# Inputs asked for behind the first load, and copies of keys and values split over two steps

**Trace summary.** The page is one execution under the profiler, slowest core; times in us unless marked ns, Lnnn a source line. Parts: engine busy times, 40 slices in busy tenths (PEclk is TensorE's granted clock), DMA queues, the critical chain, the costliest instruction groups (busy, mean ns, idle before and its releaser), DMA issues.

```text
span 291.7 us, 5936 instructions
## 1 busy us (share of the span) xinstructions
PE 266.9 (91%) x2196; PEld 129.1 (44%) x2197; DVE 234.0 (80%) x523; ACT 189.2 (65%) x371; POOL 98.0 (34%) x150
## 2 busy tenths in 40 slices
PE   8778998994999998999999899999999799998984
PEld 4445654421333332332433333333434576657773
DVE  3757896994699999999999999999312969886694
ACT  2592346893689888889888878988885422123512
POOL 5362111010559860310524619631840010203130
PEclk9999999997799999999999999999999999999999
DMA  7987990286502102101211101100000000000002
GB/s 245 225 253 237 324 283 5 76 253 182 182 3 59 54 5 56 58 9 50 57 29 30 55 19 41 57 3 2 4 0 2 0 0 3 0 1 0 2 0 72
DMA packets 18103, 21.40 MB, mean 73 GB/s; under 512 B 1974, under 2 KB 16890, under 8 KB 17534
## 3 DMA queue, kind: packets, MB, share of 16 engines
q1 hardware_dynamic: 18076, 21.04, 24.3%
HBM read 10.88 MB, written 6.82 MB: 61 GB/s over the span
## 4 chain that ended last, share of the span: by engine, by line
PE 55%; DVE 31%; ACT 6%; DMA 3%; issue 3%; SPq 1%; POOL 1%; DVEq 0%; ACTq 0%
DVE mneg L781 20%; PE ps L1211 16%; PE ps L1166 12%; PE ps L1188 3%; PE ps L1115 3%; PE ps L1363 2%; DVE x_sb L886 2%; PE ps L1122 2%; ACT parts L597 2%; PE ps L1066 2%; PE ps L1374 2%; PE ps L1223 2%; DMA qk_gq<-parts 1%; PE ps L1304 1%; PE ps L1390 1%
## 5 line engine op out<-in xcount | busy, mean ns | idle before, releaser
L781 DVE TENSOR_REDUCE mneg<-ps 128x1 f32<-128x512 f32 x256 | 159.2, 680 | 16.4 <-PE ps L1176 8.5
L597 ACT ACTIVATE parts<-ps 128x512 f32<-128x512 f32 x256 | 134.0, 592 | 30.1 <-PE ps L1198 18.4
L1166 PE MATMUL ps<-stk 60*128 60x512 bf16 x256 | 80.7, 387 | 10.2 <-DMA stk<-mrow 4.0
L1188 PE MATMUL ps<-stk 63*128 63x512 bf16 x256 | 84.4, 388 | 1.7 <-ACT parts L597 0.7
L1211 PE MATMUL ps<-parts,vb 128*32 128x512 f32 x512 | 69.2, 614 | 0.3 <-ACT oev L588 0.2
L1166 PEld LDWEIGHTS ps<-stk 60*128 60x128 bf16 x256 | 20.0, 93 | 77.1 <-DVE mneg L781 49.1
L378 POOL CAST mprt<-mneg 128x16 bf16<-128x16 f32 x16 | 3.4, 211 | 100.3 <-DVE mneg L781 76.5
L1198 PE MATMUL ps<-cb 64*128 64x64 bf16 (+1 forms) x256 | 29.4, 198 | 0.0
L1176 PE MATMUL ps<-cb 64*128 64x64 bf16 (+1 forms) x256 | 28.1, 196 | 0.0
L1188 PEld LDWEIGHTS ps<-stk 63*128 63x128 bf16 x256 | 21.1, 93 | 13.2 <-ACT parts L597 8.2
L1176 PEld LDWEIGHTS ps<-cb 64*128 64x128 bf16 x256 | 20.9, 95 | 10.8 <-issue 0.3
(11 more groups left out here) (161 smaller groups left out, 361.0 us busy)
## 6 DMA issues: line engine op xcount, KB each, us to landing
kv<-kv SPq DMA_DIRECT2D x2, 896.0 KB
stk<-qk_gk SPq DMA_DIRECT2D x16, 96.0 KB, 2.3
stk<-qk_gq SPq DMA_DIRECT2D x16, 96.0 KB, 2.3
stk<-qk_sk SPq DMA_DIRECT2D x16, 96.0 KB, 2.2
stk<-qk_sq SPq DMA_DIRECT2D x16, 96.0 KB, 2.3
stk<-mrow SPq DMA_DIRECT2D x64, 3.0 KB
kv<-kv SPq DMA_DIRECT2D x2, 512.0 KB
wc<-pk_c SPq DMA_DIRECT2D x1, 1024.0 KB, 5.4
```

The source lines that it names most:

```text
L597: act.activation(a_buf[:, (4 * n + kt) % A_BUFS, h, :], bank(st_bank(n, kt, pos)), ACT.Exp) \
L781: dve.tensor_reduce(mneg[:, step % 2, r:r + 1], bank(s_bank(step, r)), AX.X, ALU.max, negate=True) \
L1166: ins = pe.matmul(dst, stk[at:at + MROW, u, 1, pair, P * q:P * (q + 1)], stk[at:at + MROW, u, 0, pair, :], start=True, stop=u % 2 == 1)
L1188: ins = pe.matmul(bank(st_bank(step, kt, pos)), stk[at:at + MROW + PARTS, u, 0, pair, P * kt:P * (kt + 1)], stk[at:at + MROW + PARTS, u, 1 ...
```

**Starting point.**

| what | value |
|---|---|
| time, median of 3 runs | 293.46 us |
| profiled execution: its time, its span | 294.11 us, 291.7 us |
| TensorE (PE) busy | 266.9 us (91% of the span) |
| VectorE (DVE) busy | 234.0 us (80%) |
| ScalarE (ACT) busy | 189.2 us (65%) |
| GpSimd (POOL) busy | 98.0 us (34%) |
| row maxima, L781, 256 reductions | 159.2 us, 680 ns each |
| token products, L1115, 64 matmuls (4 to a product) | 17.6 us |
| share of the chain that ended last | PE 55%, DVE 31%, ACT 6%, DMA 3% |
| DMA packets | 18103, 21.40 MB |

**Reference program.**

```python
nx = _ln(x, ln1_g, ln1_b) * (1 + sc_m[:, None, :]) + sh_m[:, None, :]
o1 = _mha(nx, grid_wq, grid_wk, grid_wv, grid_wo, gb)   # bias -|i - j|
o2 = _mha(nx, reg_wq, reg_wk, reg_wv, reg_wo, rb)       # own token and its two neighbours
o3 = _mha(nx, ent_wq, ent_wk, ent_wv, ent_wo, eb)       # own token and its partner (pairs)
o4 = _mha(nx, sem_wq, sem_wk, sem_wv, sem_wo, sb)       # no bias
gate = jax.nn.softmax(jnp.concatenate([o1, o2, o3, o4], axis=-1) @ fus_wg + fus_bg, axis=-1)
fused = (gate[..., 0:1] * o1 + gate[..., 1:2] * o2 + gate[..., 2:3] * o3 + gate[..., 3:4] * o4) @ fus_wo
x = x + g_m[:, None, :] * fused
nx2 = _ln(x, ln2_g, ln2_b) * (1 + sc_f[:, None, :]) + sh_f[:, None, :]
x = x + g_f[:, None, :] * (silu(nx2 @ ffn_w1) * (nx2 @ ffn_w3) @ ffn_w2)
# then a block with linear attention, 16 heads of 8, and the output
```

**Change tried.** Inputs: of the weights `wb`, the last 512 columns (256 KB), three of the four units' constant rows of the stack (2 x 192 KB), and the rows `rw` (128 KB) are asked for after the first load of the stack and not at the start; the write `part_out(2, 0)` (384 KB) comes behind that load too. Token product 3 is made before the lead and not in it. Copies: `neighbours` takes a side, 0 for keys or 1 for values; ten copies of keys are issued in step 0 where all were, and ten copies of values in step 1, between the load and the rows of maxima for step 3. Each of the twenty carries half the bytes. The load of the later weights into `wc` (1 MB) moves from step 1 to step 3.

```diff
--- before.py
+++ after.py
@@ -44,7 +44,7 @@
 LOC_SOFT = 4
 LOC_LATE = 1
 WO_AT, FOLD_AT, MT_AT = 4, 6, 11
-LEAD = (None, 3, 4, 5, None, 6, None, 7, 8, 9, 10, 11, 12, 13, 14, 15)
+LEAD = (None, 4, 5, 6, None, 7, None, None, 8, 9, 10, 11, 12, 13, 14, 15)
 TOKENS = 2 * NT
 
 
...
@@ -231,13 +231,18 @@
             sp.dma_start(pa[:, 0:A_GW], pk_a[:, 0:A_GW]).then_inc(sm["pa_in"], 16)
             sp.dma_start(wb[:, 0:512], pk_b[:, 0:512]).then_inc(sm["wqk_in"], 16)
             sp.dma_start(x_sb[:, QT:NT, :], xs[1]).then_inc(sm["x1_in"], 16)
-            sp.dma_start(wb[:, 512:1536], pk_b[:, 512:1536]).then_inc(sm["wb_in"], 16)
+            sp.dma_start(wb[:, 512:1024], pk_b[:, 512:1024]).then_inc(sm["wb_in"], 16)
+            stk_r = stk[:, :, :, :, :].rearrange("r a b c d -> r (a b c d)")
+            one = 2 * (G // 2) * S
+
+            def stack_rows(c0, c1, done):
+
+                for half in range(2):
+                    sp.dma_start(stk_r[HALF * half + DATA:HALF * (half + 1), c0:c1], stk_c[:, c0:c1]).then_inc(done, 16)
+
+            stack_rows(0, one, sm["cst0_in"])
             sp.dma_start(cb[:, :], cst_bf).then_inc(sm["cb_in"], 16)
             sp.dma_start(pa[:, A_GW:A_END], pk_a[:, A_GW:A_END]).then_inc(sm["pg_in"], 16)
-            sp.dma_start(rw[:, R_G:R_BQ], rows[:, R_G:R_BQ]).then_inc(sm["rg_in"], 16)
-            stk_r = stk[:, :, :, :, :].rearrange("r a b c d -> r (a b c d)")
-            for half in range(2):
-                sp.dma_start(stk_r[HALF * half + DATA:HALF * (half + 1), :], stk_c).then_inc(sm["cst_in"], 16)
 
             def part_out(i, k):
 
@@ -274,33 +279,34 @@
                     sp.dma_start(stk[at:at + PARTS, u, 1, h // 2, :],
                                  mrow[PARTS * h:PARTS * (h + 1), u % 2, :]).then_inc(m_done[u][h // 2], 16)
 
-            def neighbours():
-
-
-                sp.wait_ge(sm["tok_act"], 3 * NT)
+            def neighbours(side, done):
+
+
                 for slot, to, at, edge, tile_to, tile_at in ((0, 1, 0, 0, 1, 0), (2, 0, 1, P - 1, 0, 1)):
                     far = P - 1 - edge
                     end = (NT - 1) * (edge > 0)
-                    for dst, src in ((kv[to:to + BULK, slot], kv[at:at + BULK, 1]),
-                                     (kv[to + BULK:to + P - 1, slot], kv[at + BULK:at + P - 1, 1]),
-                                     (kv[edge:edge + 1, slot, :, tile_to:tile_to + NT - 1],
-                                      kv[far:far + 1, 1, :, tile_at:tile_at + NT - 1]),
-                                     (kv[edge:edge + 1, slot, :, end], kv[edge:edge + 1, 1, :, end])):
-                        sp.dma_start(dst, src).then_inc(sm["kv_moved"], 16)
+                    for dst, src in ((kv[to:to + BULK, slot, side], kv[at:at + BULK, 1, side]),
+                                     (kv[to + BULK:to + P - 1, slot, side], kv[at + BULK:at + P - 1, 1, side]),
+                                     (kv[edge:edge + 1, slot, side, tile_to:tile_to + NT - 1],
+                                      kv[far:far + 1, 1, side, tile_at:tile_at + NT - 1]),
+                                     (kv[edge:edge + 1, slot, side, end], kv[edge:edge + 1, 1, side, end])):
+                        sp.dma_start(dst, src).then_inc(done, 16)
                 for par in range(2):
-                    sp.dma_start(kv[par::2, 4], kv[1 - par::2, 3]).then_inc(sm["kv_moved"], 16)
+                    sp.dma_start(kv[par::2, 4, side], kv[1 - par::2, 3, side]).then_inc(done, 16)
 
             for k in range(PARTS):
                 part_out(0, k)
                 part_out(1, k)
-            part_out(2, 0)
             sp.wait_ge(qk_out[0][0], OUTS)
             load(0, 0)
-            sp.dma_start(wc[:, 0:W_W1], pk_c[:, 0:W_W1]).then_inc(sm["wo_in"], 16)
-            part_out(3, 0)
-            for k in range(1, PARTS):
+            sp.dma_start(rw[:, R_G:R_BQ], rows[:, R_G:R_BQ]).then_inc(sm["rg_in"], 16)
+            for k in range(PARTS):
                 part_out(2, k)
                 part_out(3, k)
+                if k == 0:
+                    sp.dma_start(wc[:, 0:W_W1], pk_c[:, 0:W_W1]).then_inc(sm["wo_in"], 16)
+            stack_rows(one, 4 * one, sm["cst_in"])
+            sp.dma_start(wb[:, 1024:1536], pk_b[:, 1024:1536]).then_inc(sm["wb2_in"], 16)
             sp.wait_ge(qk_out[1][0], OUTS)
             load(1, 0)
             sp.dma_start(rw[:, R_BQ:R_END], rows[:, R_BQ:R_END]).then_inc(sm["rw_in"], 16)
@@ -316,12 +322,15 @@
                 if n + 1 < STEPS:
                     max_rows(n + 1)
                 if n == 0:
-                    neighbours()
-                elif n == 1:
-                    sp.dma_start(wc[:, W_W1:W_END], pk_c[:, W_W1:W_END]).then_inc(sm["wc_in"], 16)
+                    sp.wait_ge(sm["tok_act"], 3 * NT)
+                    neighbours(0, sm["kv_moved"])
                 if n + 4 < STEPS:
                     sp.wait_ge(sm["a_free"], 2 + 4 * (n + 1))
                     load(n % 4, (n + 4) // 2)
+                if n == 1:
+                    neighbours(1, sm["kv_values"])
+                elif n == 3:
+                    sp.dma_start(wc[:, W_W1:W_END], pk_c[:, W_W1:W_END]).then_inc(sm["wc_in"], 16)
 
             for pair in range(NT // 2):
                 sp.wait_ge(sm["o_ready"], pair + 1)
@@ -433,6 +442,7 @@
                                      ALU.subtract).then_inc(sm["loc_soft"], 1)
                 elif n == LOC_SOFT + 2:
                     gp.wait_ge(sm["loc_exp"], 1)
+                    gp.wait_ge(sm["kv_values"], 16 * 10)
                     link(gp.tensor_tensor(lsm[:, :, :], l5[:, 0:4:3, :], l5[:, 1:5:3, :], ALU.add))
                     gp.tensor_tensor(lsm[:, 0, :], lsm[:, 0, :], l5[:, 2, :], ALU.add).then_inc(sm["loc_sum"], 1)
                     local_weights(0)
@@ -569,6 +579,7 @@
             part1(7)
             token(1)
             token(2)
+            token(3)
             part2(6)
             part2(7)
             for i, j in enumerate(LEAD):
@@ -1104,6 +1115,8 @@
 
                 dst = bank(token_bank(j))
                 t = j % NT
+                if j == NT:
+                    pe.wait_ge(sm["wb2_in"], 16)
                 if j == 0:
                     pe.wait_ge(sm["ga_ready"], 1)
                 elif 3 <= j < 5:
@@ -1134,6 +1147,7 @@
                 qk_product(i)
             token_product(1)
             token_product(2)
+            token_product(3)
             pe.wait_ge(sm["cb_in"], 16)
 
             def wo_transposes():
@@ -1235,12 +1249,14 @@
                                        mprt[:, step % 2, q].rearrange("p h c -> p (h c)"), ident_b)
                 ins.then_inc(sm["mt_ready"], 1)
 
-            pe.wait_ge(sm["cst_in"], 32)
+            pe.wait_ge(sm["cst0_in"], 32)
             def lead_pair(i):
 
                 n, r = i // 8, 2 * i % 16
                 if r == 0:
                     pe.wait_ge(load_done[n], LOADS)
+                    if n == 1:
+                        pe.wait_ge(sm["cst_in"], 32)
                 if i == 1:
                     pe.wait_ge(sm["tok_act"], token_done(3))
                 score(n, r)
```

More of the change, by code:

```diff
@@ L197, in token_done @@
             return 2 * min(j, NT) + max(j - NT, 0)
-        names = """warm_in warmed x0_in x1_in pa_in pg_in wqk_in wb_in wo_in wc_in rg_in rw_in cb_in cst_in grid0_out sem0_out
-          grid1_out sem1_out kv_moved out_done dve_chain act_chain gp_chain tanh_c siluT silb_ready ada_mm gr_mm ga_ready gr_ready var1 rstd1 xh1_ready xT1
+        names = """warm_in warmed x0_in x1_in pa_in pg_in wqk_in wb_in wb2_in cst0_in wo_in wc_in rg_in rw_in cb_in cst_in grid0_out sem0_out
+          grid1_out sem1_out kv_moved out_done dve_chain act_chain gp_chain kv_values tanh_c siluT silb_ready ada_mm gr_mm ga_ready gr_ready var1 rstd1 xh1_ready xT1
           nx_ready qk_mm part1 resid1 part2 part3 tok_mm tok_act ones_set
```

**Predicted.** It took the stack's writes and loads to bound the first scores, and later the sync engine's queue, once, in step 1. Sum: 293.5 - 2.0 - 6.0 + 4.0 = 289.5 us, range 285.0 to 293.3.

**Effect.** Run time went up by 1.3%.

The changed kernel takes 297.60 us, the median of four runs (297.03 to 298.42), against 293.59 us before: ratio 1.0131, 95% interval 1.0094 to 1.0167. It is slower by about 4 us.

The account below looks back on a forecast made before the run.

Parts of the forecast that it names:

- -2.0 at the start: First scores: about 1.5 us less DMA traffic ahead of the first load, plus 0.5 for a fourth token product filling the gap.
- -6.0 in step 1: Sync engine's queue: keys alone take 5 to 6 us, rows of maxima go out at about 63 us, not 68.11.
- +4.0 in step 2: Copies of values between load and next rows: rows 3.8 us later, a new wait of 2.7, and some low clock.
- 1.7 for the load and 5 for ten copies: Step 2: queue time from the load's start until the next rows go out, where it was 2.92 us.
- The strongest rival in the prediction: Copies' queue hold doesn't shrink with bytes: each half over 9 us, about 297.5 us; slower by over 0.3%: chance 0.12.

**Why the prediction was wrong.**

The prediction was 289.5 us, with a range of 285.0 to 293.3; the kernel took 297.6. It summed three terms: -2.0 at the start, -6.0 in step 1, +4.0 in step 2.

The miss is 8.1 us. By the measured ratios the start missed its term by 4.4 us and the copies, with -2.0 for both steps, theirs by 3.6.

**The main cause.** What makes the kernel slower lies in step 2. The ten copies of values hold the sync engine's queue for 7.1 us between the load of step 1 and the rows of maxima that TensorE needs for step 3. In the changed kernel TensorE waits 4.45 us for those rows and then runs part of the step at the lower of its clock's two levels (granted clock 0.76 from 76 to 90 us, a 512-column matmul 0.61 us instead of 0.39). The step takes 17.3 us instead of 10.5: 4.45 us of waiting, and 2.3 more that go with the low clock. With nothing else moved than these copies, to behind the previous rows and ahead of the load, the kernel took 293.28 us instead of 297.60, ratio to the kernel before 0.9988; the wait was 1.86 us and the clock from 76 to 90 us stayed at 1.00.

**Step 1, predicted -6.0: right in kind, nearly in size.** The prediction said that ten copies of keys alone take 5 to 6 us, that the rows then go out at about 63 us, and that a wait of 4 us and the low clock behind it go. The copies took 7.0 to 8.0 us and the rows went out at 65.4 us with the split alone, at 66.4 in the whole change, so a wait of about 1 us stayed. With the split of the copies alone, step 2 began 5.2 us earlier than before (71.93 against 77.08), the wait for the rows fell from 4.01 to 1.14 us and the low clock behind it went.

**Step 2, predicted +4.0: right mechanism, size wrong.** It was foreseen that the copies of values would stand ahead of the next rows. Mis-sized was "1.7 for the load and 5 for ten copies". Ten copies took 7.1 us, so the rows went out 8.9 us after the load and not 6.7, and the wait was 4.45 us and not 2.7 (the slack, taken as 1.1 us without a row for it, was 1.5). The low clock behind it cost about 2.3 us more, where the prediction had 1.3. The term measured +6.8 in the whole change and +7.8 in the run with the split alone. The 5 us rested on the thought that a copy's time on the queue shrinks with its bytes: ten copies with keys and values took 9.35 us, and it expected 5 for half the bytes. Half the bytes took 7.1 us, and when each of these copies was issued as two, twenty issues with the same bytes took 15.3. The strongest rival in the prediction, at 297.5 us, was this one: a copy's hold doesn't shrink with its bytes, each half still takes over 9 us, step 1's loss stays and step 2 gains some 6 more. It is right in kind for the hold, not in its size. Its time met the measured one by chance: step 1's loss did not stay, and it had nothing for the start.

**The start, predicted -2.0: the step that failed most, in sign.** The prediction counted the inputs and the write moved behind the first load as saved, with a token product to fill the gap. It followed the first load up to the first scores and stopped there. That far it held: the first scores came 1.6 us earlier. But the queue feeds more than these. The writes of the second type and the deferred inputs now run together behind the first load. The last write went out as before (22.85 us against 23.00), but took 6.8 us to land instead of 4.0; the second load started 2.6 us later, and the queue, which from there on has no slack up to the rows for step 0, hands them out 2.7 us late (45.14 against 42.45). TensorE waits 1.5 us for the second load, 1.2 and 0.8 for these rows, and the first of these waits is followed by low clock as well (0.64 and 0.51 from 34 to 38 us, where it was 1.00). With this part alone the kernel took 296.37 us, ratio 1.0081: +2.4 and not -2.0.

Why the write landed late is an account from the traces and not an experiment. From 7 to 14 us the DMA engines were busy 0.46 of the time instead of 1.00; what they left was to be done behind the first load. Between the two loads they moved 2.95 MB in 12.33 us, where they had moved 1.98 MB in 8.44 us: the same rate within 2% (239 and 235 GB/s), and 0.97 MB more, which at that rate is 4 us, an estimate that meets the 3.9 us by which the loads moved apart. The Trainium skill, "DMA: Bandwidth & Descriptors", section "Queues, rings and completion order", says that an engine takes up data descriptors in the ring's order, but that a later one may finish its write before an earlier one. Transfers asked for later can so be under way beside a write that has not landed; no run here shows it directly.

**What stays open.** How the loss at the start divides, and its exact size. With the 384 KB write put back ahead of the first load alone, the kernel took 295.83 us (ratio 1.0081 against 1.0131 of the whole change); with the constant rows and weights put back alone, 298.26 (1.0156). This points to the write, though the intervals overlap. But in the traces each alone brought the two loads only 0.8 us nearer to each other, of 3.9. With the whole start back they were 8.46 us apart; putting back these two and not the rest (rows `rw`, token product 3) was not tried. With the constant rows and weights back the engines moved 2.46 MB between the loads in 11.51 us, at a lower rate (214 GB/s), so bytes alone don't settle it. The execution traced with the start changed alone began 2.1 us late, which happened in two of eight traced executions; its trace shows the direction of the loss, and the timed runs its size.

By medians and ratios the account is: start +2.4, copies +1.6 (5 to 6 gained in step 1, 7 to 8 lost in step 2), together the +4 that was measured.

**What to carry to other kernels.**

Where one queue issues everything in program order, ask of each transfer that is moved what stands behind it, and how much slack that has. The same copies made the kernel 4.3 us slower ahead of a transfer on which TensorE waits than ahead of one that is used two steps later. Splitting transfers to shorten a hold works only if the hold goes by bytes; count the issues first. Before a transfer is put off, look at what the DMA engines do in the time that it leaves: if they idle there, it only adds to a later, full stretch. And a gain at the first use of a load is not a gain until the later loads on the same queue have been followed too.

**What the runs showed of the hardware.**

In the changed kernel an issue of a copy within the on-chip memory held the queue for 0.55 to 0.94 us, whether it carried 448 KB over 112 partitions or a few KB on one. In the kernel before, with copies of up to 896 KB, single issues held it for up to 2.07 us. Loads of the stack held it for 0.43 where the DMA engines had room; writes of the parts held it for up to 1.18 us from 34 to 39 us, where the engines were full (share 1.06 to 1.08). Ten copies of full size took 9.35 us, ten of half size 7.0 to 8.0, twenty of a quarter of the full size 15.3. The Trainium skill, "DMA: Bandwidth & Descriptors", section "Anatomy of one DMA — SWDGE (gpsimd) path", gives descriptor generation as small and variable, for transfers that GpSimd issues. For these, issued by the sync engine, the traces show a hold of 0.7 us each, and ten of them ahead of the rows for step 3 set the kernel's time.

TensorE's wait of 4.45 us for a DMA was followed by the lower level of its clock (0.50 from 84 to 88 us, 0.76 over 76 to 90). With the copies placed behind the previous rows, the wait there was 1.86 us and the clock stayed at 1.00. The length of one wait doesn't tell: in the changed kernel the lower level also followed a wait of 1.51 us (0.51 from 36 to 38 us), and with the copies placed otherwise the waits of 2.89 and 0.84 us for the rows of step 0 (0.51 from 50 to 52 us). The Trainium skill, "TensorE: Matmul & The Clock Gate", section "HAM oscillation — how this bites in real kernels", tells of a kernel in which each wait for a DMA throttles the engine again. The traces agree for the waits of 4.45 us here and 4.01 us in the kernel before (0.68 from 66 to 76 us).

The same first instructions began in two ways from one execution to the next: the first write of parts went out at 10.8 to 11.5 us or, in two of the eight profiled executions, at 12.95. The six early ones had a granted clock of 1.00 over the first 14 us, the two late ones 0.88.
